# A four-layer graph network: row sums in two parts, early b1, gamma and beta, early folding, fine halves last

## The diff under test

b1 (with b2 of the MLP), gamma and beta are loaded from ScalarE's queue at the start, not behind the big loads, and b1 is prepared before the first relu. gamma and beta are turned on TensorE before layer 1's aggregation; the folding of gamma and beta into the weights moves from the middle of the MLP to its head. The row sums' sixteen passes become two groups of eight between dense products, and the tile sums that they need end earlier. The last aggregation tiles are ordered by half, the two groups of fillers go, the head of the MLP pipeline is rewritten, `a2_tile` becomes `a2_main` (both products with adjH) and `a2_fine` (the product with adjL), with most fine halves later, and three splits of adj (0, 6, 7) leave the MLP's loop. Layer 0's last sum becomes three adds, and its copies go from VectorE to ScalarE.

```diff
             sp_.dma_start(w1[:, :], t_in["L1_gnn_W1"]).then_inc(w1_in, 16)
             for j in (7, 0):
                 tile(j)
-            for row in (0, LOROW):
-                sp_.dma_start(b1in[row:row + 1, 0:HID], t_in["L1_gnn_b1"].partition_broadcast(1)).then_inc(bias_in, 16)
-                sp_.dma_start(b1in[row:row + 1, HID:], t_in["rows"][HID:HID + D].partition_broadcast(1)).then_inc(bias_in, 16)
             sp_.dma_start(wrms, t_in["rows"][0:HID].partition_broadcast(P)).then_inc(w_in, 16)
             sp_.dma_start(weights[:, :], t_in["weights"]).then_inc(w_in, 16)
-            sp_.dma_start(gb_row[:, :], t_in["rows"][HID + D:HID + 3 * D].partition_broadcast(1)).then_inc(l2_in, 16)
             sp_.dma_start(b3bc, t_in["rows"][HID + 3 * D:].partition_broadcast(P)).then_inc(l3_in, 16)
             for q in range(NQ - 1):
...
                 if j == ORDER[-1]:
                     last.then_inc(a1_mm, 1)
-            def a1_split(j):
+            def a1_split(j, gs=(0, 1)):
                 pe.wait_ge(lo_ready, LOWS.index(j) + 1)
                 pe.wait_ge(h1_hi, SPLIT.index(j) + 1)
-                for g in range(2):
+                for g in gs:
...
                          agg_lo, s // HB + 1)
                 mm(hid[s % 2][:, :], onesR[:, :], b1R[:, 0:HID], start=False, stop=True).then_inc(w1_mm, 1)
-            def row_sums():
+            def gamma_beta():
                 pe.wait_ge(l2_in, 16)
+                pe.wait_ge(ones_ready, 1)
                 for i in range(2):
                     last = mm(acc2[0][:, i:i + 1], gb_row[:, i * D:(i + 1) * D], ones[0:1, 0:1], start=True, stop=True)
                 last.then_inc(gb_mm, 1)
+
+            def row_sums(ks):
+
                 pe.wait_ge(summed_whole, NB - 1 - HALVED)
-                for k in range(NB):
-                    last = mm(acc2[1][:, k:k + 1], blk(rowsum, k), ones[:, 0:1], start=True, stop=True)
+                for k in ks:
+                    last = mm(acc2[0][:, k:k + 1], blk(rowsum, k), ones[:, 0:1], start=True, stop=True)
                 last.then_inc(rs_mm, 1)
             def hidden_turn(k):
...
                 if k % 2:
                     last.then_inc(xnT_mm, 1)
-            def a2_tile(g, j):
+            def a2_main(g, j):
+
                 pe.wait_ge(v2_hi, j + 1)
-                pe.wait_ge(lo_ready, LOWS.index(j) + 1)
-                last = split_mm(acc2[g][:, :], blk(v2H, j), blk(v2L, j), half(adjH[:, j, :], g), half(adjL[:, j, :], g),
-                                j == 0, j == NB - 1, v2_lo, j + 1)
-                if j == NB - 1:
-                    last.then_inc(a2_mm, 1)
+                mm(acc2[g][:, :], blk(v2H, j), half(adjH[:, j, :], g), start=j == 0, stop=False)
+                pe.wait_ge(v2_lo, j + 1)
+                mm(acc2[g][:, :], blk(v2L, j), half(adjH[:, j, :], g), start=False, stop=False)
+
+            def a2_fine(g, js, last):
+
+                for j in js:
+                    pe.wait_ge(lo_ready, LOWS.index(j) + 1)
+                    pe.wait_ge(v2_hi, j + 1)
+                    done = mm(acc2[g][:, :], blk(v2H, j), half(adjL[:, j, :], g), start=False, stop=last and j == js[-1])
+                if last:
+                    done.then_inc(a2_mm, 1)
             def fold_weights():
                 pe.wait_ge(fold_done, 1)
+                pe.wait_ge(w_in, 32)
                 mm(acc2[1][:, P:P + D], fold[:, :], wneigh, start=True, stop=True)
                 mm(acc2[1][:, P + D:P + 2 * D], fold[:, :], wneigh, start=True, stop=False)
                 mm(acc2[1][:, P + D:P + 2 * D], fold[:, :], wself, start=False, stop=True).then_inc(fold_mm, 1)
...
             keep_busy(turn, 10)
             layer0_gather()
             layer0_bias()
+            gamma_beta()
             keep_busy(turn, 7)
             a1_tile(1, 0)
             a1_tile(1, 1)
...
                 eps_tile(k)
             layer0_support()
             a1_split(3)
+            for k in LATE:
+                eps_tile(k)
             layer0_spread()
             a1_split(4)
-            for k in LATE:
-                eps_tile(k)
             for j in (6, 7):
                 a1_tile(j, 0)
                 a1_tile(j, 1)
-            a1_split(5)
+            a1_split(5, (0,))
             eps_tile(0)
             a1_tile(0, 0)
+            a1_split(5, (1,))
             a1_tile(0, 1)
-            keep_busy(turn, 4)
             hidden(0)
             hidden(1)
-            keep_busy(turn, 4)
+            fold_weights()
+            row_sums(range(0, ROWS_A))
             hidden(2)
-            for s in range(1, NB):
-                hidden_turn(s - 1)
-                if s == 2:
-                    row_sums()
-                if s + 2 < NB:
-                    hidden(s + 2)
-                if 4 <= s < NB - 1:
-                    a2_tile(0, s - 4)
-                    xn_turn(s - 4)
-                if s == NB - 1:
+            hidden_turn(0)
+            second(0)
+            hidden_turn(1)
+            row_sums(range(ROWS_A, NB))
+            hidden(3)
+            second(1)
+            hidden_turn(2)
+            hidden(4)
+            hidden(5)
+            second(2)
+            for k in range(3, NB):
+                hidden_turn(k)
+                if k + 3 < NB:
+                    hidden(k + 3)
+                if k >= 6:
+                    a2_main(0, k - 3)
+                second(k)
+                if k < 6:
+                    a2_main(0, k - 3)
+                xn_turn(k - 3)
+                if k == 3:
+                    a2_fine(0, [0], False)
+                if k == 6:
+                    a2_fine(0, [3], False)
                     pe.wait_ge(ws_done, 1)
-                    a2_tile(1, 0)
-                second(s - 1)
-                if s == 3:
-                    fold_weights()
-            hidden_turn(NB - 1)
-            a2_tile(0, 3)
-            xn_turn(3)
-            second(NB - 1)
-            a2_tile(1, 1)
-            a2_tile(0, 4)
-            xn_turn(4)
+                    a2_main(1, 0)
+                if k == 7:
+                    a2_fine(0, [1, 4], False)
+            a2_main(0, 5)
+            xn_turn(5)
+            a2_fine(0, [2, 5], False)
+            a2_main(1, 1)
             self_part(0)
             self_part(1)
-            a2_tile(0, 5)
-            xn_turn(5)
-            a2_tile(1, 2)
-            a2_tile(0, 6)
+            a2_main(1, 2)
+            a2_main(0, 6)
             xn_turn(6)
+            a2_main(1, 3)
             self_part(2)
             xn_turn(7)
-            a2_tile(0, 7)
-            a2_tile(1, 3)
+            a2_main(0, 7)
+            a2_fine(0, [6, 7], True)
+            a2_main(1, 4)
+            a2_main(1, 5)
             neighbour_part(0)
             neighbour_part(1)
             self_part(3)
-            for j in (4, 5, 6, 7):
-                a2_tile(1, j)
+            a2_main(1, 6)
+            a2_main(1, 7)
+            a2_fine(1, range(NB), True)
             neighbour_part(2)
             neighbour_part(3)
             a3_half(0)
...
             act.dma_start(ident[:, :], t_in["ident"]).then_inc(small_in, 16)
             act.dma_start(s20[N0:N0 + 1, :, :].rearrange("m g d -> m (g d)"), t_in["in0"][0:1, begin["b2"]:begin["b2"] + G0 * D]).then_inc(b2_in, 16)
             act.dma_start(eps1[:, :], t_in["L1_gnn_epsilon"].partition_broadcast(1)).then_inc(eps_in, 16)
+            act.dma_start(b1in[0:LOROW + 1:LOROW, 0:HID], t_in["L1_gnn_b1"].partition_broadcast(2)).then_inc(bias_in, 16)
+            act.dma_start(b1in[0:LOROW + 1:LOROW, HID:], t_in["rows"][HID:HID + D].partition_broadcast(2)).then_inc(bias_in, 16)
+            act.dma_start(gb_row[:, :], t_in["rows"][HID + D:HID + 3 * D].partition_broadcast(1)).then_inc(l2_in, 16)
             def split_hi(j):
...
             act.wait_ge(l0_fmax, 1)
             a(fex[:, :], fus, ACT.Exp, bias=fmx[:, 1:2], accum_out=fsum[:, 0:1]).then_inc(l0_exp, 1)
             nc.scalar.preload_act_table_set("silu_and_others")
+            act.wait_ge(bias_in, 32)
+            act.wait_ge(b1_clear, 1)
+            a(b1hi[LOROW:, :], b1in[LOROW:, :], ACT.Copy).then_inc(b1_hi, 1)
+            a(b1R[0:1, :], b1in[0:1, :], ACT.Copy).then_inc(b1_done, 1)
             act.wait_ge(ln1_shift, 1)
             for k in EARLY:
                 relu1(k)
...
             for k in SPLIT:
                 act.wait_ge(h1_done, k)
                 a(blk(h1H, k), blk(h1, k), ACT.Copy).then_inc(h1_hi, 1)
-            for j in (3, 4, 5, 2, 6):
+            split_hi(3)
+            split_hi(4)
+            act.wait_ge(l0_s2, 1)
+            a(s20[0:N0, 0:HB, :].rearrange("m g d -> m (g d)"), turn[0:N0, :], ACT.Copy)
+            a(s20[0:N0, HB, :], mlp[0:N0, 0:D], ACT.Copy).then_inc(l0_s2c, 1)
+            for j in (5, 2, 6):
                 split_hi(j)
             act.wait_ge(w1_in, 16)
             a(w1H[:, :], w1[:, :], ACT.Copy).then_inc(w1_hi, 1)
             split_hi(7)
-            act.wait_ge(bias_in, 64)
```

(132 more changed lines are left out.)

## The program it belongs to

```python
h = relu(layernorm(x));  x = x + L0(h, adj)                 # 25 nodes, 5 groups

h = relu(layernorm(x))                                      # layer 1
agg = epsilon * h + adj @ h                                 # 1024 x 128
u = agg @ W1 + b1                                           # 1024 x 512
u = silu(u * rsqrt(mean(u * u) + 1e-6) * rms_weight)
x = x + u @ W2 + b2

h = relu(layernorm(x))                                      # layer 2
xn = layernorm(h) * gamma + beta
s_out, s_in = rsqrt(adj.sum(axis=0)), rsqrt(adj.sum(axis=1))   # 0 where the sum is 0
x = x + softplus(xn @ W_self + (I - s_out * adj * s_in) @ xn @ W_neigh)

h = relu(layernorm(x))                                      # layer 3
x = x + relu(norm(adj) @ (h @ W.T + b))
```

## The kernel as it stood

| | before |
|---|---|
| device time, median of 3 | 101.19 us (100.91 to 102.01) |
| the profiled execution's own time | 100.25 us |
| its span, slowest core | 98.1 us (cores 96.6 to 98.1) |
| TensorE busy | 88.6 us, 90% |
| VectorE busy | 73.5 us, 75% |
| ScalarE busy | 53.2 us, 54% |
| chain that ended last | PE 57%, DVE 26%, issue 6%, POOL 6%, ACT 4% |

### Profiler output for the unedited kernel

How to read it: one execution, slowest core, us unless ns; L and a number is a source line. 1 busy time by engine, 2 the same in 40 slices (tenths; PEclk the granted TensorE clock), 3 DMA queues, 4 the chain that set the end, 5 groups by cost and what they waited for, 6 DMA issues and landing times.

```text
span 98.1 us, 1594 instructions; the slowest of 8 cores (96.6 to 98.1 us)
## 1 busy us (share of the span) xinstructions
PE 88.6 (90%) x482; PEld 69.4 (71%) x482; DVE 73.5 (75%) x257; ACT 53.2 (54%) x122; POOL 28.6 (29%) x54
## 2 busy tenths in 40 slices
PE   4999999999999999999979789979999889679950
PEld 3677567967656778989949467868788569558930
DVE  5735783889979989842999999998529889943591
ACT  0650891799293379403783574327748896471210
POOL 0053400000230052251405239312200597487000
PEclk9999999999999999966999999999999999999997
DMA  2999999999920000000000000000000000000033
GB/s 51 179 273 302 330 301 364 328 339 207 165 102 0 0 0 3 0 0 0 7 0 0 0 0 3 0 0 0 7 0 0 0 0 0 0 7 3 0 107 107
DMA packets 4408, 7.81 MB, mean 80 GB/s; under 512 B 391, under 2 KB 2733, under 8 KB 4400
## 3 DMA queue, kind: packets, MB, share of 16 engines
q1 hardware_dynamic: 3704, 7.38, 26.4%
q10 hardware_dynamic: 696, 0.34, 1.3%
HBM read 7.19 MB, written 0.52 MB: 79 GB/s over the span
## 4 chain that ended last, share of the span: by engine, by line
PE 57%; DVE 26%; issue 6%; POOL 6%; ACT 4%; ACTq 0%
PE turn L248 11%; PE acc L261 9%; DVE adjL L729 6%; POOL rs L1111 5%; PE acc L252 5%; PE acc L255 5%; PE acc L253 4%; PE mlp L373 3%; DVE u L942 2%; PE hid L308 2%; PE acc L353 2%; PE turn L319 2%; DVE w L1057 2%; PE acc L276 2%; DVE v2L L929 2%
## 5 line engine op out<-in xcount | busy, mean ns | idle before, releaser
L252 PE MATMUL acc<-adjH,v2H 128*128 128x512 f32 (+1 forms) x46 | 18.0, 390 | 1.9 <-ACT v2H L612 1.8
L255 PE MATMUL acc<-adjH,v2L 128*128 128x512 f32 (+1 forms) x46 | 16.8, 366 | 1.3 <-DVE v2L L929 1.3
L253 PE MATMUL acc<-adjL,v2H 128*128 128x512 f32 (+1 forms) x46 | 16.3, 354 | 0.0
L1111 POOL TENSOR_TENSOR rs<-ve,power 128x2 f32<-128x2 f32 (+3 forms) x7 | 6.5, 927 | 27.0 <-DVE ve L764 18.0
L248 PE MATMUL turn<-still 128*128 128x512 f32 x30 | 11.4, 530 | 1.5 <-DVE still L779 1.5
L255 PEld LDWEIGHTS acc<-adjH,v2L 128*128 128x128 f32 x46 | 8.6, 188 | 4.6 <-DVE v2L L929 2.6
L252 PEld LDWEIGHTS acc<-adjH,v2H 128*128 128x128 f32 x46 | 8.7, 189 | 3.9 <-ACT v2H L612 2.2
L564 ACT ACTIVATE adjH<-raw 128x1024 fp32r<-128x1024 f32 x8 | 8.4, 1054 | 3.1 <-DMA raw<-in_adjT 3.1
L729 DVE TENSOR_TENSOR adjL<-raw,adjH 128x1024 fp32r<-128x1024 f32 x8 | 9.7, 1212 | 0.3 <-ACT adjH L564 0.3
L248 PEld LDWEIGHTS turn<-still 128*128 128x128 f32 x30 | 7.4, 256 | 3.5 <-DVE still L779 1.5
L373 PE MATMUL mlp<-weights,sT 128*128 128x128 f32 x64 | 9.7, 299 | 0.0
(11 more groups left out here) (191 smaller groups left out, 189.2 us busy)
## 6 DMA issues: line engine op xcount, KB each, us to landing
raw<-in_adjT SPq DMA_DIRECT2D x8, 512.0 KB, 13.5
w<-in_w SPq DMA_DIRECT2D x2, 640.0 KB, 10.6
weights<-in_weights SPq DMA_DIRECT2D x1, 448.0 KB, 16.3
out<-w SPq DMA_DIRECT2D x3, 128.0 KB, 1.9
x<-in_x ACTq DMA_DIRECT2D x1, 256.0 KB, 3.2
w<-in_L_gnn_W SPq DMA_DIRECT2D x1, 256.0 KB, 15.0
rows<-in_rows SPq DMA_DIRECT2D x1, 256.0 KB, 14.7
x<-in_x SPq DMA_DIRECT2D x1, 192.0 KB, 4.5
```

Of the source, the lines that this page charges most:

```text
L252: mm(dst, sH, mH, start=start, stop=False)
L253: mm(dst, sH, mL, start=False, stop=False)
L255: return mm(dst, sL, mH, start=False, stop=stop)
L1111: return gp.tensor_tensor(dst, src, power[0:dst.shape[0], 0:n], ALU.pow)
```

## Measured

New time over old: 1.094, so slower.

| | before | changed |
|---|---|---|
| device time, median of 4 | 101.44 us (100.91 to 102.01) | 110.89 us (110.28 to 111.85) |
| ratio, 95% interval | | 1.094 (1.077 to 1.111) |
| the profiled execution's own time | 100.25 us | 110.33 us |
| its span, slowest core | 98.1 us | 108.4 us (cores 106.3 to 108.4) |
| TensorE busy | 88.6 us, 90% | 90.7 us, 84% |

A forecast was written before the change was run, and what follows sets the result against it. The prediction took TensorE to bound the kernel nearly throughout, and in the MLP also the chain through VectorE. From 101.2 us it took 4.1 us of gains and added 2.2 us of costs: 99.3 us, range 96.8 to 101.6.

The forecast's parts named there:

- Three splits leave the loop, worth 1.5 us: MLP loop, 46 to 64 us: three of five 1.2 us splits leave it, priced as a gain of 1.5 us.
- The first big product starts 1.6 us late, and all of it stays: Kernel's head: waits for gamma, beta and b1 delay this product about 1.6 us; TensorE has no slack before 32 us.
- My bound for the landing: Kernel's head: gamma, beta and b1, issued behind ident on ScalarE's queue, land at 10.3 us or later.
- The way out that I named: Transfers land near 12 us, head costs 3 us, clock dip moves to 35 to 38 us, returning 1.7 us: 102.4 us.
- The clock behind the row sums, 1.7 us: 42 to 46 us, granted clock 0.57: splitting the row sums and moving them ahead gains 1.7 us.
- The fillers go, 0.9 us: Two groups of four filler products, 0.92 us each, go; half becomes a wait for aggL: 0.9 us gained.
- The last splits, 0.6 us: End of the MLP: splits 6 and 7 stand ahead of v2L and the last fine halves, costing about 0.6 us.

## Afterwards

### Why the prediction was wrong

**Main cause.** The change moved the high part of v2 one tile later in ScalarE's order, behind a square that hangs on VectorE's weighing, while VectorE still wants it a turn earlier. VectorE's low-part step then waited 5.3 us in all, and in the first turns that have it the MLP became a closed loop of 4.5 us a node tile (3.8 and 4.2 us before). Moving the high part one turn earlier in ScalarE's order, and nothing else, took the kernel from 110.89 to 105.27 us: 5.6 of the 9.5 us lost. The second cause is the head of the kernel, where TensorE waits for gamma and beta and the first relu for b1. With gamma, beta and b1 used late as well, the kernel took 102.76 us, another 2.5 us; with the head alone put right it took 108.23 us, 2.7 us less. So the two are nearly additive in the kernel's time. For a single core the head cost more than these 2.7 us: with it put right alone, the cores that kept their full clock ended at 101.6 to 102.2 us (106.3 to 108.4 in the changed kernel), and the slowest two, at 106.2 and 106.3 us, lost most of that to a halved clock in the MLP. The last 1.4 us to the kernel before (101.38 us in the same session) weren't tested. With both put right six cores ended at 97.9 to 98.2 us, as the slowest did before (98.1), and two at 100.7 us with a granted clock of 0.966; the part from the last tile's sum to the end took 33.2 us, with the late fine halves and late splits, against 31.3 us before.

**"Three splits leave the loop, worth 1.5 us": the wrong step, with the wrong sign.** I priced the loop by VectorE's busy share (16.92 of 18 us) and took work away from it. Once the order changes, the loop's length is set by the chain through the engines: over the same five turns, from the sum of node tile 2 to that of tile 7, VectorE's busy time fell from 16.2 to 14.1 us, and the turns took 21.3 us instead of 17.3. The diff showed `v2_high(s - 3)` in turn s = k + 1 become `v2_high(k - 3)` in turn k, while `v2_low(k - 2)` stayed; I never paired the two. With the pair restored the same five turns took 15.9 us, which is 1.4 us under the kernel before: the 1.5 us were there, behind that wait. The last of the five turns also has a dip of the clock (0.50 from about 69.5 to 73 us, on all eight cores 0.91 on average from 60 to 80 us), which went with the restored pair (1.00). On order the Trainium skill (PSUM — Partial Sum Buffer, Engine vs sequencer instructions) says that the queues of ScalarE, VectorE and GpSimd are strictly first in, first out. The trace agrees: both inputs of v2's high part of tile 0 were ready at 54.07 us, and it ran at 55.87 us, right behind the square.

**"The first big product starts 1.6 us late, and all of it stays": mechanism right, size wrong by a factor of three to four.** It started 5.2 us late and ended 6.3 us late. My bound for the landing was 10.3 us, taken from ident (1.97 + 8.2 us, which is 10.2); gb_row, the row of gamma and beta, was used at 12.04 us. The way out that I named had the landing right (near 12 us) and still priced the head at 3 us. Two terms were missing. The wait idles TensorE for 2.8 us, and behind it the granted clock was 0.50 up to about 18.5 us, so that seven fillers cost 3.3 us instead of 1.8. And b1 was a second, parallel wait: b1 landed at 11.66 us, two copies and a subtraction put the first relu at 14.3 us. With only gamma and beta used late the slowest core still started that product at 15.95 us and the kernel took 117.1 us (one execution); with only b1 used late it was 15.84 us and 114.7 us. That TensorE has no slack was right as far as it went: 6.3 us late behind the first product and 6.5 us late when the second hidden product's last pass starts (34.58 to 41.09 us). But it is only TensorE's. With the head put right the next limit comes up, VectorE's tile sums ahead of the aggregate's low part, where TensorE waited 1.8 us instead of 0.8 and in every execution at least one core had a mean clock of 0.952; in the traced one core 4 ran for 10 us at 0.50 behind that wait. So of 6.3 us only 2.7 came back. On the transfers the Trainium skill (DMA: Bandwidth & Descriptors, Queues, rings and completion order) says that each DMA engine goes round robin between its queue rows, a packet at a time. By that rule the small load on ScalarE's queue had to share the DMA engines that carried it with the tiles of adj on the other queue. The trace is in line with it: 1 KB took 7.3 us while the queues ran at 298 to 325 GB/s. It doesn't show that this sharing was the cause: loads ahead on its own queue are a rival that no run here separates, though ident (64 KB), issued 2.8 us before it there, had landed at 8.9 us.

**"The clock behind the row sums, 1.7 us": right in mechanism and about in size.** From the first to the third tile's sum the mean granted clock rose from 0.83 to 1.00, which is worth 1.7 of the 10.1 us that the stretch took before (an estimate). That it went to 7.6 us, 2.5 us less, isn't the clock alone: about 1.5 us of TensorE work (half of the row sums' 1.88 us and 0.53 us for gamma and beta) now stands ahead of it, and TensorE's idle time in it grew from 0.1 to 0.6 us. What the prediction had as its strongest way out, that the dip moves elsewhere, happened as well, though not to 35 to 38 us: to 12 to 18.5 us and to 69.5 to 73 us.

**"The fillers go, 0.9 us": not found.** With the head put right, and on a core at full clock, the first tile's sum still came at 40.79 us against 39.41 before. Where four fillers had taken 0.92 us there was now a wait of 1.8 us, and the folding and half of the row sums, about 1.5 us of TensorE work, had moved ahead of that sum. How much is due to each wasn't isolated.

**"The last splits, 0.6 us": too small.** Splits 6 and 7 and the last fine halves now stand behind the last tile's sum, and the part from there to the end grew by 1.8 us. This was read from the traces and not isolated.

### What to carry to other kernels

When a diff reorders a loop over several in-order engines, write down for each value in which turn it is made and in which it is read, on both sides; a hand-over that lost one turn of slack closes a loop, and no busy share shows it beforehand. A load that is issued early isn't there early: find the first instruction of each engine that needs it, and price the stall together with the slow clock behind it. With eight cores and the slowest counting, a dip that two cores of eight have is the kernel's time.

### What the hardware showed that I had not expected

- An idle stretch cost more than its length, and not in step with it. In the changed kernel, behind 2.8 us of idle with seven fillers after it, the granted clock was 0.50 until about 18.5 us. With only gamma and beta used late, behind 5.39 us of idle and the fillers ahead of it, it was 0.50 from 14 to 30 us on the slowest core, and the kernel took 117.1 us; in the same execution one core with 3.63 us of idle also had 0.50 in that stretch, another with 3.71 us had 0.90.
- With the head alone put right, in one execution, all eight cores waited the same 1.8 us for the low part of the aggregate. Five kept a clock of 1.00 throughout (spans 101.6 to 102.2 us), one lost some only in the kernel's head (103.7 us), and two lost theirs behind the wait: core 4 fell to 0.50 from 36 to 46 us (106.3 us), core 7 to means of 0.56 and 0.76 from 35 to 40 and 40 to 45 us, and to 0.83 again from 60 to 70 us (106.2 us).
- With 1 KB to move, a load that was issued at 4.72 us was used at 12.04 us; ident, with 64 KB, had taken 8.2 us in the kernel before (issued at 1.97 us) and took 7.0 us in the changed one (issued at 1.94 us).
